# Selective-scan mixer: the dt*x product by three channel tiles, the gate product by two, and a group's mean one group earlier

**Trace summary.** The page is one execution under the profiler, slowest core; times in us unless marked ns, Lnnn a source line. Parts: engine busy times, 40 slices in busy tenths (PEclk is TensorE's granted clock), DMA queues, the critical chain, the costliest instruction groups (busy, mean ns, idle before and its releaser), DMA issues. The chain is left out here.

```text
span 2776.9 us, 49104 instructions
## 1 busy us (share of the span) xinstructions
PE 2368.1 (85%) x17113; PEld 2025.7 (73%) x17114; DVE 1936.8 (70%) x2914; ACT 1426.3 (51%) x3548; POOL 1210.4 (44%) x768
## 2 busy tenths in 40 slices
PE   6999997788888888888888763999999779989987
PEld 6999997788788888888788663455555467777765
DVE  7667436999999999999999855333333377777553
ACT  3332447888888888888888511111111133333432
POOL 2300003666666666666666655011110355555330
PEclk9998998999999999999999955999999988989987
DMA  5910000000000000000000064367764221111000
GB/s 208 414 66 1 1 1 32 32 32 33 32 33 32 33 32 33 32 33 33 32 32 32 1 208 140 119 203 272 235 204 158 77 62 46 33 46 33 9 9 16
DMA packets 68130, 213.79 MB, mean 77 GB/s; under 512 B 12736, under 2 KB 18112, under 8 KB 65088
## 3 DMA queue, kind: packets, MB, share of 16 engines
q1 hardware_dynamic: 27680, 100.68, 10.6%
q0 software_dynamic: 28416, 88.64, 9.8%
q10 hardware_dynamic: 11808, 21.50, 2.0%
HBM read 134.15 MB, written 76.62 MB: 76 GB/s over the span
## 5 line engine op out<-in xcount | busy, mean ns | idle before, releaser
L873 POOL TENSOR_TENSOR m_hs<-m_hs,m_BC 128x1040 f32<-128x1040 f32 x256 | 619.1, 2418 | 383.3 <-DVE m_hs L986 383.3
L794 ACT ACTIVATE m_dA<-m_dt,m_A 128x128 f32<-128x128 f32 x2048 | 614.4, 393 | 186.5 <-DVE m_hs L986 110.4
L669 PE MATMUL m_py<-m_hs,ident 128*128 128x130 f32 x4096 | 536.0, 286 | 139.2 <-POOL m_hs L873 139.0
L986 DVE TENSOR_TENSOR_SCAN m_hs<-m_dA,m_own 128x1040 f32<-128x1040 f32 x256 | 592.9, 2316 | 37.8 <-ACT m_dA L794 25.1
L669 PEld LDWEIGHTS m_py<-m_hs,ident 128*128 128x128 f32 x4096 | 503.2, 199 | 158.2 <-POOL m_hs L873 156.2
L971 DVE TENSOR_TENSOR m_own<-m_BC,m_own 128x1040 f32<-128x1040 f32 x256 | 318.6, 1245 | 18.0 <-DVE m_own L943 3.9
L621 PE MATMUL m_pw<-m_xg,m_w_in 128*128 128x130 f32 x2048 | 272.7, 294 | 47.3 <-DVE m_xc L934 34.7
L621 PEld LDWEIGHTS m_pw<-m_xg,m_w_in 128*128 128x128 f32 x2048 | 264.2, 209 | 50.9 <-DVE m_xc L934 37.7
L1484 PE MATMUL e_pG<-ew_gu,e_xT 128*128 x656 | 229.3, 493 | 14.9 <-DMA ew_d<-in_down_w 8.8
L1461 POOL DMA_DIRECT2D ex<-regions x80 | 43.0, 538 | 367.8 <-PE e_pX L1475 345.4
L1484 PEld LDWEIGHTS e_pG<-ew_gu,e_xT 128*128 128x128 f32 x656 | 120.2, 193 | 113.7 <-issue 48.5
(11 more groups left out here) (299 smaller groups left out, 4235.5 us busy)
## 6 DMA issues: line engine op xcount, KB each, us to landing
m_BC<-xs SPq DMA_DIRECT2D x16, 2080.0 KB, 9.9
slots<-a_zero POOLq DMA_DIRECT2D x48, 512.0 KB, 38.1
ew_gu<-in_gate_up_w SPq DMA_DIRECT2D x32, 768.0 KB
slots<-e_y ACTq DMA_DIRECT2D x82, 256.0 KB, 6.3
ex<-regions POOLq DMA_DIRECT2D x80, 256.0 KB, 3.0
regions<-a_zero POOLq DMA_DIRECT2D x16, 512.0 KB, 26.1
ew_d<-in_down_w SPq DMA_DIRECT2D x32, 256.0 KB
ew_d<-in_down_w SPq DMA_DIRECT2D x64, 128.0 KB
```

Source lines behind the costliest of these rows:

```text
L669: mm = pe.matmul(py[k % 2][:, 0:MT], ident[:, :], hs[u % NB][:, n, :], start=False, stop=(half == 1 and n == HN - 1))
L794: act.activation(images(dA[u % NB][:, n, :])[:, :, 1:TOK], images(dt[b][:, k, :])[:, :, 1:TOK], ACT.Exp, scale=A[:, at:at + 1]).then_inc(d ...
L873: pool.tensor_tensor(hs[u % NB][:, :, :], hs[u % NB][:, :, :], BC[b][:, ST + half * HN:ST + (half + 1) * HN, :], ALU.mult).then_inc(prod_r ...
L986: dve.tensor_tensor_scan(hs[u % NB][:, :, :].rearrange("p n t -> p (n t)"), dA[u % NB][:, :, :].rearrange("p n t -> p (n t)"), bu, 0.0, AL ...
```

**Timings so far.**

| what | value |
|---|---|
| time, median of 3 (lowest, highest) | 2751.99 us (2751.74, 2752.54) |
| the profiled execution, which is one of its own: span, first to last instruction | 2776.9 us |
| PE busy (matmul) in the span | 85% |
| DVE busy | 70% |
| ACT busy | 51% |
| POOL busy | 44% |
| from 600 to 1500 us, inside the mixer: DVE busy, by stretches of 100 us | 93.5% to 95.7% |
| same stretch: PE, ACT, POOL busy | 82.6 to 88.1%, 80.2 to 87.5%, 63.0 to 71.0% |

**Computes.**

```python
def _L0_attn_ref(x, norm_w, in_proj_w, conv_w, conv_b, x_proj_w, dt_w, dt_b, A_log, D_param, out_proj_w):
    xn = x * jax.lax.rsqrt(jnp.mean(x * x, axis=-1, keepdims=True) + EPS) * norm_w
    x_inner, z = jnp.split(jnp.einsum('bld,ed->ble', xn, in_proj_w), 2, axis=-1)
    ...                                           # causal convolution of 4 taps over the tokens
    xc = _silu(xc)
    x_ssm = jnp.einsum('bld,ed->ble', xc, x_proj_w)
    dt = jax.nn.softplus(x_ssm[..., -1:] * dt_w[:, 0] + dt_b)
    ...                                           # B_p, C_p: 16 columns each; A = -exp(A_log)
    def step(h, inp):
        dt_t, B_t, C_t, u_t = inp
        dA = jnp.exp(dt_t[..., None] * A)
        h = dA * h + (dt_t * u_t)[..., None] * B_t[:, None, :]
        return h, jnp.sum(h * C_t[:, None, :], axis=-1) + D_param * u_t
    ...
    return jnp.einsum('ble,de->bld', y * _silu(z), out_proj_w) + residual

h = h + _L0_attn_ref(_layernorm(h, axis=-1), ...)
```

**Patch.** The product dt*x, one DVE call for each of the 8 channel tiles of a group, becomes three calls of 3, 3 and 2 tiles, each behind the scan that ends the tiles before. The gate product becomes one DVE call for two tiles, whose sums now stand side by side in one `m_py` bank; the sums of mean and variance move to that bank's third part. The mean of a group is made on PE three groups ahead instead of two (at unit 12 instead of unit 0), `m_dev` is taken behind scan 2 instead of ahead of scan 4, and the variance is copied at unit 10 instead of unit 8. On ACT, `log_var` and `root` move from behind the step sizes at unit 11 to behind the exponentials of unit 14; `scale_x` on DVE stays behind scan 13. POOL's add that finishes dt is split at tile 3 instead of tile 1. The core of the diff, without the waits and calls that only follow from it:

```diff
 LOG_AT = (10, 12, 14)
-MEAN_OF, VAR_OF, SQUARE_AT, RESID_AT, SCALE_AT = 0, 2, 8, (1, 3), 13
+MEAN_OF, VAR_OF, SQUARE_AT, RESID_AT, SCALE_AT = 6, 2, 8, (1, 3), 13
+PAIRS = ET // 2
+DEV_AT, VAR_AT, ROOT_AT = 2, 10, 14
 CONV_AT, ADD_AT = 3, 11
...
         py = [ctx.enter_context(nc.psum_tensor(f"m_py{i}", [P, 512], F32)) for i in range(2)]
+        STAT = slice(2 * MT, 3 * MT)
         pw = [ctx.enter_context(nc.psum_tensor(f"m_pw{i}", [P, 512], F32)) for i in range(3)]
...
         du = [flat[:, UNIT + i * MT:UNIT + (i + 1) * MT] for i in range(3)]
+        TRIO = (0, 3, 6, ET)
...
                 for k in range(FT):
-                    mm = pe.matmul(py[bank][:, MT:2 * MT], mean_w[:, :], hT[:, k, bass.ds(q * MT, MT)], start=(k == 0), stop=(k == FT - 1))
+                    mm = pe.matmul(py[bank][:, STAT], mean_w[:, :], hT[:, k, bass.ds(q * MT, MT)], start=(k == 0), stop=(k == FT - 1))
                 mm.then_inc(mean_done, 1)
...
-            def turn(g, b, first=False, last=False, more=True):
+            def turn(g, b, first=False, last=False, more=True, later=True):
                 for u in range(NU):
                     k, half = divmod(u, 2)
+                    bank, at = k // 2 % 2, slice(k % 2 * MT, (k % 2 + 1) * MT)
+                    if u % 4 == 0:
+                        if k >= 4 or not first:
+
+                            pe.wait_ge(y_ready, g * PAIRS + k // 2 - 1)
+                        if k == VAR_OF:
+                            if more:
+                                pe.wait_ge(dev_ready, g + 3)
+                                var(g + 2, bank)
+                        if later and k == MEAN_OF:
+                            mean(g + 3, bank)
                     if half == 0:
-                        if k >= 2 or not first:
-
-                            pe.wait_ge(y_ready, g * ET + k - 1)
-                        if more and k == MEAN_OF:
-                            mean(g + 2, k % 2)
-                        if more and k == VAR_OF:
-                            var(g + 2, k % 2)
-                        pe.matmul(py[k % 2][:, 0:MT], skip[:, k, :], xc[b][:, k, :], start=True, stop=False)
+                        pe.matmul(py[bank][:, at], skip[:, k, :], xc[b][:, k, :], start=True, stop=False)
                     pe.wait_ge(prod_ready, g * NU + u + 1)
                     for n in range(HN):
-                        mm = pe.matmul(py[k % 2][:, 0:MT], ident[:, :], hs[u % NB][:, n, :],
+                        mm = pe.matmul(py[bank][:, at], ident[:, :], hs[u % NB][:, n, :],
                                        start=False, stop=(half == 1 and n == HN - 1))
...
             pe.wait_ge(var_ready, 2)
+            mean(2, 1)
             turn(0, 0, first=True)
...
                 turn(i * 2 + 2, 0)
-            turn(MG - 3, 1)
-            turn(MG - 2, 0, more=False)
-            turn(MG - 1, 1, last=True, more=False)
+            turn(MG - 3, 1, later=False)
+            turn(MG - 2, 0, more=False, later=False)
+            turn(MG - 1, 1, last=True, more=False, later=False)
             for part in range(2):
...
                     k, half = divmod(u, 2)
-                    if u == 0 or u == 2:
-                        act.wait_ge(dt_ready, g * 2 + 1 + k)
+                    if u == 0 or k == TRIO[1] and half == 0:
+                        act.wait_ge(dt_ready, g * 2 + 1 + (k > 0))
                     if more and u == SQUARE_AT:
...
                             steps(g + 1)
-                            if more:
-                                log_var(g + 2)
-                                root(g + 2)
                         if u == STEP_AT + 1:
                             relus(1 - b)
+                        if more and u == ROOT_AT:
+                            log_var(g + 2)
+                            root(g + 2)
...
                     pool.wait_ge(relu_ready, (q + 1) * ET)
-                    for lo, hi in ((0, 1), (1, ET)):
+                    for lo, hi in ((0, TRIO[1]), (TRIO[1], ET)):
                         pool.tensor_tensor(dt[b][:, lo:hi, :], dt[b][:, lo:hi, :], e1[:, lo:hi, :], ALU.add).then_inc(dt_ready, 1)
...
                     dve.wait_ge(xg_ready, q)
-                dve.tensor_tensor(dev[:, :, :], hT[:, :, bass.ds(q * MT, MT)], py[bank][:, MT:2 * MT].unsqueeze(1).broadcast_to([P, FT, MT]),
+                dve.tensor_tensor(dev[:, :, :], hT[:, :, bass.ds(q * MT, MT)], py[bank][:, STAT].unsqueeze(1).broadcast_to([P, FT, MT]),
                                   ALU.subtract).then_inc(dev_ready, 1)
...
-            def step_input(g, b, k):
-                if k < 2:
-                    dve.wait_ge(dt_ready, g * 2 + 1 + k)
-                if k == 0:
+            def step_inputs(g, b, t):
+
+                lo, hi = TRIO[t:t + 2]
+                if t < 2:
+                    dve.wait_ge(dt_ready, g * 2 + 1 + t)
+                if t == 0:
                     dve.wait_ge(u_ready, g + 1)
-                dve.tensor_tensor(du[k % 3], dt[b][:, k, :], xc[b][:, k, :], ALU.mult).then_inc(du_ready, 1)
-
-            def finish_y(g, b, k, norm=False):
-
-                dve.wait_ge(summed, g * NU + 2 * k + 2)
-                if norm and k == MEAN_OF:
-
-                    deviations(g + 2, k % 2)
-                if norm and k == VAR_OF:
-                    take_var(g + 2, k % 2)
-                dve.tensor_tensor(y[b][:, k, :], py[k % 2][:, 0:MT], zs[b][:, k, :], ALU.mult).then_inc(y_ready, 1)
+                dve.tensor_tensor(flat[:, UNIT:UNIT + (hi - lo) * MT].rearrange("p (k t) -> p k t", t=MT), dt[b][:, lo:hi, :],
+                                  xc[b][:, lo:hi, :], ALU.mult).then_inc(du_ready, 1)
+
+            def finish_pair(g, b, j):
+
+                dve.wait_ge(summed, g * NU + 4 * j + 4)
+                dve.tensor_tensor(y[b][:, 2 * j:2 * j + 2, :], py[j % 2][:, 0:2 * MT].rearrange("p (k t) -> p k t", t=MT),
+                                  zs[b][:, 2 * j:2 * j + 2, :], ALU.mult).then_inc(y_ready, 1)
...
                         dve.wait_ge(BC_in, (g + 1) * 16)
-                    dve.wait_ge(du_ready, g * ET + k + 1)
+                    trio = k // 3
+                    dve.wait_ge(du_ready, g * (len(TRIO) - 1) + trio + 1)
                     if u > 0 or not first:
...
                     dve.tensor_tensor(bu.rearrange("p (n t) -> p n t", t=MT), BC[b][:, half * HN:(half + 1) * HN, :],
-                                      du[k % 3].unsqueeze(1).broadcast_to([P, HN, MT]), ALU.mult).then_inc(bu_ready, 1)
-                    if half == 0:
-                        if k >= 2:
-                            finish_y(g, b, k - 2, more)
+                                      du[k - TRIO[trio]].unsqueeze(1).broadcast_to([P, HN, MT]), ALU.mult).then_inc(bu_ready, 1)
+                    if u % 4 == 2:
+                        if u > 2:
+                            if more and u == VAR_AT:
+                                dve.wait_ge(summed, g * NU + u - 2)
+                                take_var(g + 2, 1)
+                            finish_pair(g, b, u // 4 - 1)
                         elif not first:
-                            finish_y(g - 1, 1 - b, ET - 2 + k)
+                            finish_pair(g - 1, 1 - b, PAIRS - 1)
+                    elif half == 0:
+                        pass
                     elif not last and CONV_AT <= u < CONV_AT + NP:
...
                                            ALU.mult, ALU.add).then_inc(scanned, 1)
-                    if half == 0 and k + 1 < ET:
-                        step_input(g, b, k + 1)
+                    if half == 1 and k + 1 in TRIO[1:-1]:
+                        step_inputs(g, b, trio + 1)
                     if u == NU - 1 and not last:
-                        step_input(g + 1, 1 - b, 0)
+                        step_inputs(g + 1, 1 - b, 0)
+                    if more and u == DEV_AT:
+                        if not first:
+                            dve.wait_ge(y_ready, g * PAIRS)
+                        deviations(g + 2, 1)
                     if more and u == SCALE_AT:
```

More of the change, by code:

```diff
@@ L599, in var @@
                 for k in range(FT):
-                    mm = pe.matmul(py[bank][:, MT:2 * MT], mean_w[:, :], sq[:, k, :], start=(k == 0), stop=(k == FT - 1))
+                    mm = pe.matmul(py[bank][:, STAT], mean_w[:, :], sq[:, k, :], start=(k == 0), stop=(k == FT - 1))
                 mm.then_inc(var_done, 1)
@@ L641, in out_tiles @@
                 if part == 0:
-                    pe.wait_ge(y_ready, (g + 1) * ET)
+                    pe.wait_ge(y_ready, (g + 1) * PAIRS)
                     if last:
@@ L917, in take_var @@
                     dve.wait_ge(ln_ready, q * 2)
-                dve.tensor_copy(variance[:, :], py[bank][:, MT:2 * MT]).then_inc(var_ready, 1)
+                dve.tensor_copy(variance[:, :], py[bank][:, STAT]).then_inc(var_ready, 1)
             def scale_x(q, b):
@@ L1014, in _ @@
             scale_x(1, 1)
-            step_input(0, 0, 0)
```

(4 more changed lines are left out.)

**Predicted.** VectorE was taken to set the mixer's pace, now idling for ScalarE's moved `root`. 2.6 us in 14 groups (36) plus 0.4 us in 16 (6) made about 42 us more: 2794 us, range 2770 to 2812.

**Outcome.** The kernel now needs 1.4% more time.

The changed kernel took 2791.69 us (median of 4 runs, 2791.07 to 2793.82) against 2752.26 us for the kernel before (2751.74 to 2756.05) in the same comparison: 1.0143 times as long, 95% interval 1.0129 to 1.0158, or 39.4 us more. The profiled execution has a span of 2789.9 us.

What follows compares the result with a forecast made beforehand.

Steps and rivals of the forecast that it cites:

- The late logarithms and exponential: ScalarE, unit 14: moved work lets `scale_x` start near 1020.4 against 1017.82, 2.6 us later in 14 groups, 36 us.
- the time won at unit 11: ScalarE, unit 11: two logarithms (0.70) and about 0.4 of exponential leave; exponentials of unit 14 end at 1016.8, not 1017.9.
- Nothing is won back: Mixer, behind `scale_x`: everything shifts, and the next group's dt hangs on scan 14, so the 2.6 us delay stays.
- The small calls are nearly free: VectorE, mixer: scan starts 3.86 us apart with a dt*x call, 3.87 without; merging removes almost nothing.
- The rival in the prediction: VectorE: no wait at unit 14, merged calls save some 1.9 us a group over 16 groups; 2722 us; faster 0.09.
- The wider calls cost 0.4 us a group: VectorE: wider calls no longer fit the gaps, first dt*x waits for three tiles of dt; 6 us over 16 groups.
- the first term: VectorE's wait for ScalarE's moved `root` ahead of `scale_x`: 2.6 us in 14 groups, 36 us.
- the second: Wider merged calls on VectorE: 0.4 us a group in 16 groups, 6 us.

**Why the prediction came out right, and which of its terms did not.**

**The main cause.** The kernel became 39.4 us slower (2791.69 against 2752.26 us) because the two logarithms and the exponential of the layer norm (`log_var` and `root`) moved, on ScalarE, behind the exponentials of unit 14, while the VectorE instruction that needs their result, the product `m_xg`, stayed behind scan 13. VectorE, which sets the pace of the mixer, stands about 3 us there in each of 14 groups: from the end of scan 5, for which ScalarE last waits, to the start of `m_xg` it is 35.7 us instead of 32.7. This move alone, made in the kernel before, cost 43.8 us; taken out of the change, it left 5.8 us of the loss.

**The late logarithms and exponential: right in mechanism, too small in size.** The prediction put two table loads, two logarithms and an exponential at 3.7 us behind unit 14; they took 3.72. It put the shift of a group at 2.6 us; with this move alone `m_xg` came 3.0 us later. Of the missing 0.4 us, 0.2 lies in the time won at unit 11: 1.1 us was assumed, but neighbouring records on ScalarE overlap. From the end of the step sizes' logarithm to the next exponentials it was 2.23 us before and is 1.32 us now, so 0.9 us was won. Another 0.1 us is the hand-over to VectorE: `m_xg` starts 0.10 us behind the end of the exponential. As a sum: 36 us were predicted for this term, and 43.8 us were measured (37 to 48 by the interval).

On the table load the Trainium skill, "ScalarE: Activation LUTs", section "What ACT_TABLE_LOAD costs", gives about 1.28 us for the load and about 1.38 us more for a drain. The trace agrees with the first, 1.28 us in each row, and not with the second: the load starts 0.02 us behind the instruction ahead of it, and the next instruction starts 0.01 us behind the load.

**"Nothing is won back": right.** With this move alone, the rest of a group, from `m_xg` to the end of the next scan 5, takes 39.4 us on average, as before. ScalarE waited about 5 us for the next group's dt before and waits 6.0 us in the changed kernel; it has slack there that it can't use, since dt comes from GpSimd behind scan 14.

**The small calls are nearly free: right.** Merging dt*x and gate products looked like a saving of their records, 0.28 us each. With 112 dt*x calls left out of the kernel before, it was only 7.9 us faster, 0.07 us a call. In the kernel before, a unit's scan follows the one before by 3.87 us without such a call and by 3.86 us with a dt*x call or with a gate product, as the calls fill gaps between the scan and its input. For the gate product these rows are all there is: no run left it out alone. The Trainium skill, "VectorE: DVE Perf Modes", section "The TRN2 errata — SBUF-src ops pay a fixed extra latency per instruction", says that many small tiles pay a fixed latency each. The records fit that: dt*x takes 0.28 us for 130 elements in a partition and 0.56 us for 390, where no GpSimd instruction is running when it starts. But the time of this kernel does not follow the records. The rival in the prediction, that each merged call saves its record's fixed part, was priced at 1.9 us a group. The records give about 1.3, an estimate: three dt*x calls in one save 0.28 us, two in one half of that, and two gate products in one 0.15.

**The wider calls cost 0.4 us a group: right in size beside early logarithms, wrong in cause, and not to be added.** With the logarithms and the exponential put back, the merged calls and the other moves cost 5.8 us, and 6 were predicted. But the prediction took its 0.4 us from no row; it blamed the widths and a wait for three tiles of dt, and no such wait stands in VectorE's list. The trace shows that VectorE's products of two SBUF operands are held while GpSimd runs an instruction: in that run `m_xg` took 1.60 us instead of 0.68 us, and in the changed kernel dt*x of two tiles takes 1.17 us, ending 0.29 us behind a GpSimd step, where three tiles take 0.56 us when none is running as they start. Moving one GpSimd step away from `m_xg` brought it back to 0.68 us and the kernel from 2758.9 to 2747.7 us, 6.1 us ahead of the one before. So the term's size was met by luck. How much of the 6.1 us the merged calls brought is not shown, since GpSimd's step was not moved in the kernel before.

In the change itself this cost can't be added to that of the late logarithms: with the merged calls the kernel took 1.0143 times as long (1.0129 to 1.0158), with the late logarithms and exponential alone 1.0153 times (1.0134 to 1.0173), so merging added nothing that can be measured. From the end of scan 5 to `m_xg` it is 35.7 us in both, since VectorE waits for ScalarE there, and held calls in that stretch vanish in the wait. The profiled executions agree: from the first scan to the last it is 1135.1 us in the kernel before, 1177.2 with the late logarithms and exponential alone and 1174.1 with the whole change.

So the predicted 42 us came as near to 39.4 as they did partly by luck: the first term was 8 us too small (36 against 43.8), and the second, put at 6 us, came to nothing or a few us less than nothing (39.4 - 43.8 = -4.4, which the two intervals cover).

**What to carry to other kernels.**

When work moves to a later place on one engine, look up where its consumer stands on the engine that sets the pace, and count the producer's queue from the last point where it waited to the end of the moved work; the gap is paid in every round. Before merging small calls on the busiest engine, compare the distance between its large instructions with and without a small one: here it was 3.86 and 3.87 us, so there was next to nothing to win. Moving the consumer later instead of the producer earlier only passed the wait on here: with `m_xg` behind scan 15 the kernel was 24 us slower than the change, with TensorE now late and the record of `m_xg`, held by GpSimd, 2.87 us long.

**What the runs showed of the hardware that was not expected.**

A VectorE product with both operands in SBUF does not run beside a GpSimd instruction on SBUF operands. `m_xg`, 520 elements in a partition, took 0.68 us when it started while GpSimd was idle; 0.95 us in the changed kernel, when it started 0.39 us before the end of a GpSimd product; 1.59 us when it started 1.35 us after a GpSimd add began, and 2.88 us when it started 0.40 us after a GpSimd product began. In all three held cases it ended 0.56 us behind the end of the GpSimd instruction that was running. The dt*x products show the same: three tiles, 0.56 us where they start first, took 1.61 us and ended 0.43 us behind GpSimd's adds, and one tile, 0.28 us where it starts first, took 1.33 us and ended 0.16 us behind them. So a held product does almost all of its work after GpSimd is done. The scans and `bu`, which take one operand from PSUM, show 2.3 and 1.25 us beside GpSimd or without it. The one that starts first keeps the other waiting: where `m_xg` went first, GpSimd's product took 2.76 us instead of 2.4. The Trainium skill, "SBUF — State Buffer", section "Who interferes with whom", states as a rule that a VectorE instruction with two SBUF inputs contends with a GpSimd instruction that reads SBUF, and that the order of issue decides which of the two is blocked. These rows agree with it. A long VectorE record is then a wait that no list of waits shows.
